# The scan's preparation as a stage of its own, one sequence ahead, in the gate and up banks

**Profiler page.** How to read it: one execution, slowest core, us unless ns; L and a number is a source line. 1 busy time by engine, 2 the same in 40 slices (tenths; PEclk the granted TensorE clock), 3 DMA queues, 4 the chain that set the end, 5 groups by cost and what they waited for, 6 DMA issues and landing times. The chain is left out here.

```text
span 4085.6 us, 81699 instructions
## 1 busy us (share of the span) xinstructions
PE 3666.8 (90%) x29740; PEld 2764.4 (68%) x29740; DVE 3519.3 (86%) x5974; ACT 3020.7 (74%) x5991; POOL 2700.2 (66%) x2163
## 2 busy tenths in 40 slices
PE   1689999999999999999999999999999999999986
PEld 0367766767766667776666776666777666677664
DVE  6489888889988888988888988988998888899884
ACT  1367887777887777788777778777778877777872
POOL 1456766776776667676666676666677667667644
PEclk9899999999999999999999999999999999999987
DMA  1000000000000000000000000000000000000000
GB/s 29 11 11 17 6 17 12 17 17 17 11 13 12 17 17 17 17 6 17 12 17 17 17 6 17 12 17 17 17 17 6 12 17 16 17 17 6 12 12 11
DMA packets 46452, 57.93 MB, mean 14 GB/s; under 512 B 7463, under 2 KB 41704, under 8 KB 46056
## 3 DMA queue, kind: packets, MB, share of 16 engines
q1 hardware_dynamic: 46056, 52.72, 3.9%
HBM read 19.16 MB, written 16.78 MB: 9 GB/s over the span
## 5 line engine op out<-in xcount | busy, mean ns | idle before, releaser
L803 DVE TENSOR_TENSOR_SCAN state<-w_ps,decay 128x512 f32<-128x512 f32 x1024 | 1211.4, 1211 | 31.2 <-PE w_ps L1192 20.1
L1126 PE MATMUL gu_ps<-wgu,qxT 128*128 128x352 f16 x6144 | 1064.1, 324 | 181.9 <-DVE hid L730 139.4
L1126 PEld LDWEIGHTS gu_ps<-wgu,qxT 128*128 128x128 f16 x6144 | 579.4, 100 | 616.9 <-DVE hid L730 188.3
L1192 PE MATMUL w_ps<-bdif,x_parts 128*128 128x129 f16 (+1 forms) x12288 | 846.5, 221 | 24.6 <-DVE state L803 21.1
L1192 PEld LDWEIGHTS w_ps<-bdif,x_parts 128*128 128x128 f16 x12288 | 767.2, 98 | 98.6 <-issue 53.2
L813 DVE SCALAR_TENSOR_TENSOR c_state<-state,inv_A,rep_ps 128x512 f32<-128x512 f32 x1024 | 726.4, 736 | 13.8 <-PE y_ps L1212 10.1
L1133 PE MATMUL td_ps<-wd,qhT 128*128 128x256 f32 x3072 | 728.6, 388 | 4.2 <-ACT qhT L926 4.2
L1005 ACT ACTIVATE decay<-dt,A_sb 128x512 f32<-128x512 f32 x1024 | 679.0, 714 | 4.9 <-DVE state L803 3.1
L995 ACT ACTIVATE bdif<-dif,B_tok 128x129 f16<-128x129 f16 x2048 | 637.3, 397 | 5.2 <-PE w_ps L1192 1.0
L1133 PEld LDWEIGHTS td_ps<-wd,qhT 128*128 128x128 f32 x3072 | 575.7, 194 | 78.5 <-ACT qhT L926 6.8
L926 ACT COPY qhT<-td_ps 128x256 f32<-128x256 f32 x768 | 282.0, 367 | 443.4 <-PE td_ps L1107 438.4
(11 more groups left out here) (143 smaller groups left out, 4275.5 us busy)
## 6 DMA issues: line engine op xcount, KB each, us to landing
x_in<-in_L_attn_x SPq DMA_DIRECT2D x32, 512.0 KB, 3.7
x_s<-x_a SPq DMA_DIRECT2D x32, 512.0 KB, 2.9
out<-x_out SPq DMA_DIRECT2D x32, 512.0 KB, 2.8
hid<-in_L_ffn_w_gate SPq DMA_DIRECT2D x1, 704.0 KB
bdif<-in_L_ffn_w_up SPq DMA_DIRECT2D x1, 704.0 KB
val<-in_L_ffn_w_down SPq DMA_DIRECT2D x1, 704.0 KB, 13.4
W_rBC<-in_L_attn_W_dt SPq DMA_DIRECT2D x1, 64.0 KB
W_dt_sb<-in_L_attn_W_dt SPq DMA_DIRECT2D x1, 64.0 KB
```

The source lines that it names most:

```text
L803: v.tensor_tensor_scan(state[:, n % 2, gi, :], w_ps[:, gi, :], decay[:, n % 2, gi, :], 0.0, ALU.add, ALU.mult).then_inc(state_ready.sem, 1)
L1126: last = te.matmul(gu_ps[:, m, 0:FH], qxT[:, t // 2, 4 * (t % 2) + xp * G + c], wgu[:, c, wp, a:a + FH], start=begin, stop=end)
L1192: last = te.matmul(w_ps[:, gi, t * P:t * P + wide], x_parts[:, xp, t, gi * P:(gi + 1) * P], bdif[:, n % NB, t, bp, 0:wide], start=(t, xp, ...
```

**Timings so far.**

| | before |
|---|---|
| median of 3 runs | 4089.68 us (4085.27 to 4096.99) |
| the profiled execution | 4087.75 us, span 4085.6 us, mean granted clock 0.962 |
| PE, TensorE matmuls, busy | 3666.8 us, 90% |
| DVE, VectorE, busy | 3519.3 us, 86% |
| ACT, ScalarE, busy | 3020.7 us, 74% |
| POOL, GpSimd, busy | 2700.2 us, 66% |
| scan instructions (L803, DVE) | 1024 of 1211 ns |

**Computes.**

```python
def ffn(x):                                   # weights 704 x 256, quantised in the same way as x
    gate, y = fp4_linear(x, w_gate), fp4_linear(x, w_up)
    return fp4_linear(silu(gate) * y, w_down)

def attn(x):                                  # N = 16 states, R = 64
    BC = x @ W_in + b_in
    Bm, Cm = BC[..., :N], BC[..., N:]
    dt = clip(softplus((x @ W_dt1 + b_dt1) @ W_dt2 + b_dt2), 1e-7, 1e6)
    tmp = A * dt[..., None]
    B_barX = expm1(tmp) / tmp * dt[..., None] * Bm[:, :, None, :] * x[..., None]
    h = scan over tokens of h = exp(tmp) * h + B_barX
    return sum(h * Cm[:, :, None, :], axis=-1) + D * x

x = x + 0.5 * ffn(layernorm(x))
x = x + attn(layernorm(x))
out = x + 0.5 * ffn(layernorm(x))
```

**Patch.** The preparation becomes stage R, for sequence `it` in iteration `it`, so one iteration ahead of its scan. It stands behind the end of A and behind the last gate and up matmuls of C (`C.gu7`), and works in the two banks of `gu_ps`. The values that it hands to the scan, `x_parts`, `B_tok`, `B_lo`, `C_parts` and `dt`, have two buffers each, taken by the parity of the sequence; the waits for their readers go two sequences back. The transposes of the next quantised input (`tx`), which also use `gu_ps`, wait for the last read of z. The matmul `k0` waits for the last scan step of the sequence before, where the transposes of B used to. The lists of all engines are reordered. The instructions of the preparation and their sizes stay as they are.

```diff
 
 ORDER = {
     "PE": """
-    A.gu0 A.gu1 A.gu2 S.xt0 A.gu3 S.rb0 A.gu4 S.bt0 A.gu5 S.z0 S.c0 S.k0 S.k1 A.gu6 S.e0 S.e1 S.w0 S.w1 A.gu7
-    A.ht0 A.ht1 C.tx0 A.ht2 S.w2 A.dn0 S.w3 S.w4 A.ht3 S.c1 S.p0 S.p1 A.ht4 S.w5 S.p2 A.ht5 S.c2 C.tx1 A.dn1
-    S.w6 S.w7 C.gu0 S.w8 S.w9 S.c3 S.p3 C.gu1 C.gu2 S.w10 S.p4 S.c4 C.gu3 S.p5 S.w11 S.p6 S.w12 A.ht6 S.p7 S.c5
-    C.gu4 S.w13 A.ht7 S.p8 S.w14 S.c6 A.ht8 S.p9 S.p10 S.w15 C.gu5 A.dn2 S.c7 S.p11 S.w16 A.ht9 S.p12 S.w17 S.c8
-    C.gu6 A.ht10 S.p13 S.p14 S.w18 S.w19 A.ht11 S.c9 C.gu7 S.p15 A.dn3 S.w20 S.w21 C.ht0 S.p16 S.p17 C.ht1 S.p18
-    S.p19 C.ht2 S.c10 S.w22 C.dn0 S.w23 S.w24 C.ht3 S.p20 S.p21 C.ht4 S.c11 S.w25 C.ht5 S.w26 C.dn1 S.w27 S.c12
-    C.ht6 S.p22 S.p23 C.ht7 S.w28 S.c13 C.ht8 S.p24 S.p25 C.dn2 S.w29 S.c14 C.ht9 S.p26 S.p27 C.ht10 S.w30 S.w31
-    C.ht11 S.c15 S.p28 C.dn3 N.tx0 N.tx1 S.p29 S.p30 S.p31
+    A.gu0 S.k0 S.c0 A.gu1 A.gu2 A.gu3 S.k1 A.gu4 S.w0 A.gu5 A.gu6 A.gu7 S.w1 S.e0 S.e1 S.w2 S.p0 S.w3 A.ht0 S.w4
+    A.ht1 S.p1 A.ht2 C.tx0 S.c1 A.dn0 S.w5 S.c2 A.ht3 S.p2 S.p3 A.ht4 S.w6 A.ht5 S.w7 C.tx1 A.dn1 S.p4 C.gu0
+    S.w8 S.w9 C.gu1 S.c3 C.gu2 S.w10 S.w11 S.c4 S.p5 A.ht6 C.gu3 S.p6 S.w12 S.w13 A.ht7 S.p7 S.p8 S.p9 S.c5
+    A.ht8 C.gu4 S.w14 S.w15 S.c6 C.gu5 A.dn2 C.gu6 A.ht9 S.p10 S.p11 S.c7 A.ht10 S.w16 S.w17 A.ht11 C.gu7 A.dn3
+    S.w18 S.w19 C.ht0 S.c8 S.p12 S.p13 S.p14 C.ht1 C.ht2 S.p15 S.p16 R.xt0 S.c9 S.w20 R.rb0 S.p17 S.p18 S.c10
+    R.bt0 S.p19 S.w21 S.w22 R.z0 C.dn0 S.w23 S.w24 C.ht3 S.c11 S.p20 S.p21 C.ht4 S.w25 S.w26 C.ht5 S.p22 S.c12
+    C.dn1 S.w27 C.ht6 S.p23 S.p24 C.ht7 S.w28 C.ht8 S.p25 S.c13 C.dn2 S.w29 S.c14 C.ht9 S.p26 S.w30 C.ht10 S.p27
+    S.w31 C.ht11 S.p28 S.c15 C.dn3 N.tx0 S.p29 N.tx1 S.p30 S.p31
     """,
     "DVE": """
-    S.ln0 A.hid0 C.ln0 A.hid1 A.am0 A.hid2 C.xa0 C.xa1 C.xs0 A.hid3 A.am1 A.qs0 C.xm0 S.cb0 A.hid4 S.tb0 S.sc0
-    A.qm0 S.k0 S.k1 A.hid5 S.dt0 A.hid6 A.am2 C.qy0 C.xm1 A.qm1 A.hid7 S.g0 A.am3 S.p0 S.g1 S.g2 A.res0 S.p1
-    S.g3 S.p2 S.p3 C.qy1 A.qs1 S.g4 S.g5 S.p4 S.g6 S.g7 S.p5 S.g8 C.hid0 S.g9 A.qm2 C.hid1 A.res1 S.p6 S.p7
-    C.am0 C.hid2 S.g10 S.p8 A.qm3 C.hid3 S.p9 C.am1 S.g11 S.g12 S.p10 S.p11 S.g13 C.qs0 C.hid4 S.p12 S.p13 S.g14
-    C.hid5 S.g15 C.qm0 A.res2 S.p14 S.p15 C.am2 S.g16 S.g17 S.p16 S.p17 C.qm1 C.hid6 S.g18 S.g19 S.p18 C.hid7
-    S.p19 C.am3 C.qs1 A.res3 S.g20 S.g21 N.ln0 S.p20 S.g22 S.p21 C.res0 C.qm2 C.qm3 S.g23 S.g24 N.xa0 S.p22
-    S.p23 S.g25 S.g26 C.res1 N.xa1 S.p24 S.p25 N.xs0 S.g27 S.g28 S.p26 S.p27 C.res2 N.xm0 N.xm1 S.g29 S.p28
-    S.p29 S.g30 S.g31 N.qy0 N.qy1 S.p30 S.p31 C.res3 S.y0
+    C.ln0 A.hid0 A.hid1 S.k0 C.xa0 C.xa1 A.hid2 C.xs0 A.am0 A.hid3 A.am1 S.k1 A.qs0 C.xm0 A.hid4 A.hid5 A.qm0
+    A.am2 A.hid6 S.g0 A.hid7 S.p0 S.g1 S.g2 C.qy0 A.qm1 S.p1 A.am3 C.xm1 S.g3 S.p2 S.p3 S.g4 A.res0 S.g5 C.qy1
+    A.qs1 S.p4 S.g6 S.g7 S.p5 C.hid0 A.qm2 A.res1 S.g8 C.hid1 S.g9 S.p6 S.p7 C.hid2 S.g10 S.g11 S.p8 C.hid3
+    A.qm3 S.p9 S.g12 S.g13 C.am0 S.p10 S.p11 C.am1 C.hid4 C.qs0 S.g14 S.p12 C.hid5 S.g15 C.qm0 A.res2 S.p13
+    C.hid6 C.am2 S.p14 S.p15 S.g16 S.g17 C.hid7 C.am3 C.qs1 A.res3 R.ln0 N.ln0 C.qm1 S.p16 S.g18 S.p17 S.g19
+    S.p18 S.p19 S.g20 R.sc0 R.tb0 C.qm2 R.cb0 N.xa0 N.xa1 S.g21 S.g22 S.p20 S.p21 C.res0 S.g23 S.g24 S.p22 S.p23
+    R.dt0 S.g25 C.qm3 S.g26 C.res1 S.p24 S.p25 N.xs0 S.g27 S.p26 S.p27 S.g28 C.res2 N.xm0 S.g29 S.p28 S.p29
+    N.xm1 S.g30 S.g31 N.qy0 N.qy1 S.p30 S.p31 C.res3 S.y0
     """,
     "ACT": """
-    A.gu0 A.gu1 S.ln0 A.gu2 C.ln0 S.xt0 A.gu3 C.ax0 S.rb0 A.gu4 S.xh0 A.ah0 A.gu5 S.b0 S.z0 A.gu6 A.ah1 C.ax1
-    A.gu7 S.d0 A.ht0 S.b1 A.ht1 S.d1 A.ht2 S.d2 S.d3 S.b2 S.b3 S.b4 A.ht3 A.ht4 C.tx0 A.ht5 S.d4 S.d5 S.d6 S.d7
-    S.d8 C.tx1 A.ah2 S.d9 S.d10 C.gu0 S.b5 C.gu1 S.b6 C.gu2 S.b7 S.b8 A.ah3 C.gu3 S.d11 S.d12 S.d13 S.d14 S.d15
-    A.ht6 C.gu4 A.ht7 S.b9 S.b10 A.ht8 S.b11 C.gu5 C.ah0 C.ah1 S.d16 S.d17 S.d18 S.d19 A.ht9 C.gu6 A.ht10 A.ht11
-    S.b12 C.gu7 S.b13 S.d20 S.d21 S.d22 C.ht0 C.ht1 C.ht2 C.ah2 S.d23 C.ah3 S.d24 S.d25 N.ln0 C.ht3 C.ht4 C.ht5
-    S.d26 S.b14 S.b15 S.d27 C.ht6 S.d28 C.ht7 C.ht8 N.ax0 N.ax1 S.d29 C.ht9 S.d30 S.d31 C.ht10 C.ht11 N.tx0
-    N.tx1
+    S.d0 A.gu0 A.gu1 C.ln0 A.gu2 S.b0 A.gu3 S.b1 S.b2 C.ax0 A.gu4 A.gu5 A.ah0 A.gu6 A.gu7 S.d1 S.d2 S.d3 S.d4
+    A.ah1 C.ax1 A.ht0 A.ht1 S.d5 A.ht2 S.b3 S.b4 S.b5 S.d6 A.ht3 S.d7 A.ht4 A.ht5 S.d8 S.d9 C.tx0 C.tx1 S.d10
+    S.d11 C.gu0 A.ah2 A.ah3 C.gu1 S.b6 S.b7 C.gu2 S.b8 A.ht6 C.gu3 S.d12 S.d13 S.d14 A.ht7 S.d15 S.d16 S.d17
+    C.gu4 A.ht8 S.b9 S.b10 C.gu5 S.b11 C.ah0 C.gu6 C.ah1 A.ht9 A.ht10 A.ht11 C.gu7 S.d18 S.b12 C.ht0 S.d19 S.d20
+    S.d21 C.ht1 R.ln0 C.ht2 C.ah2 R.xt0 R.xh0 S.d22 S.d23 R.rb0 N.ln0 S.b13 S.d24 R.z0 C.ht3 C.ht4 S.d25 C.ht5
+    C.ah3 S.d26 S.d27 S.b14 S.b15 C.ht6 C.ht7 C.ht8 S.d28 S.d29 S.d30 S.d31 N.ax0 C.ht9 C.ht10 N.ax1 C.ht11
+    N.tx0 N.tx1
     """,
     "POOL": """
-    S.ln0 C.ln0 C.xv0 C.xv1 A.mv0 S.bl0 S.bl1 A.mv1 C.mx0 S.xl0 A.mh0 A.qp0 A.mh1 S.bl2 A.qp1 C.mx1 S.bl3 A.mv2
-    A.mv3 S.bl4 S.bl5 S.bl6 S.bl7 A.mh2 A.qp2 A.mh3 S.bl8 S.bl9 C.mv0 C.mv1 A.qp3 C.mh0 S.bl10 C.qp0 C.mh1
-    S.bl11 S.bl12 C.mv2 C.mv3 S.bl13 N.ln0 C.qp1 C.mh2 S.bl14 C.qp2 C.mh3 N.xv0 N.xv1 C.qp3 S.bl15 N.mx0 N.mx1
+    C.ln0 S.bl0 S.bl1 S.bl2 C.xv0 C.xv1 A.mv0 C.mx0 A.mh0 A.mv1 A.qp0 A.mh1 S.bl3 A.qp1 C.mx1 A.mv2 A.mv3 S.bl4
+    S.bl5 A.mh2 A.qp2 S.bl6 S.bl7 A.mh3 S.bl8 S.bl9 S.bl10 C.mv0 C.mv1 A.qp3 C.mh0 C.qp0 S.bl11 S.bl12 C.mv2
+    R.ln0 N.ln0 C.mh1 C.qp1 R.xl0 C.mh2 C.mv3 C.qp2 S.bl13 S.bl14 S.bl15 C.mh3 N.xv0 N.xv1 C.qp3 N.mx0 N.mx1
     """,
 }
 
@@ -82,6 +82,11 @@
     def at(self, unit, n):
 
         return unit * self.per_unit + n
+
+
+def before(unit, n):
+
+    return unit >= n
 
...
-        x_parts = sb("x_parts", [P, 2, T, DM], F16)
+        x_parts = sb("x_parts", [P, 2, 2, T, DM], F16)
         B_hi = sb("B_hi", [P, T, N], F16)
-        B_tok = sb("B_tok", [P, T, N])
-        B_lo = sb("B_lo", [P, T, N], F16)
-        C_parts = sb("C_parts", [P, L], F16)
+        B_tok = sb("B_tok", [P, 2, T, N])
+        B_lo = sb("B_lo", [P, 2, T, N], F16)
+        C_parts = sb("C_parts", [P, 2, L], F16)
         CB = sb("CB", [ROW_B + N + 1, L])
         rBC = sb("rBC", [PR, L])
         soft = sb("soft", [P, G, L])
-        dt = sb("dt", [P, G, L])
+        dt = sb("dt", [P, 2, G, L])
...
             def take_B(seq):
                 dve.wait_ge(B_ps.sem, B_ps.at(seq, 1))
-                if not first(seq):
-                    dve.wait_ge(b_lo_ready.sem, b_lo_ready.at(seq - 1, N))
-                    dve.wait_ge(b_hi_ready.sem, b_hi_ready.at(seq - 1, N))
-                B_bank = w_ps[:, 0, 0:T * N].rearrange("p (t n) -> p t n", t=T)
+                if before(seq, 2):
+                    dve.wait_ge(b_lo_ready.sem, b_lo_ready.at(seq - 2, N))
+                    dve.wait_ge(b_hi_ready.sem, b_hi_ready.at(seq - 2, N))
+                B_bank = gu_ps[:, 1, 0:T * N].rearrange("p (t n) -> p t n", t=T)
                 v.tensor_copy(B_hi[:], B_bank).then_inc(B_ready.sem, 1)
                 dve.wait_ge(B_ready.sem, B_ready.at(seq, 1))
-                v.tensor_copy(B_tok[:], B_hi[:]).then_inc(B_ready.sem, 1)
-                v.tensor_tensor(B_lo[:], B_bank, B_hi[:], ALU.subtract).then_inc(B_ready.sem, 1)
+                v.tensor_copy(B_tok[:, seq % 2], B_hi[:]).then_inc(B_ready.sem, 1)
+                v.tensor_tensor(B_lo[:, seq % 2], B_bank, B_hi[:], ALU.subtract).then_inc(B_ready.sem, 1)
 
             def times_B(seq):
                 dve.wait_ge(r_ready.sem, r_ready.at(seq, 1))
-                v.scalar_tensor_tensor(CB[ROW_B:ROW_B + N, :], y_ps[ROW_C:PR, 0, :], b_C[ROW_B:ROW_B + N, :],
+                if not first(seq):
+                    dve.wait_ge(w_ready.sem, w_ready.at(seq - 1, G))
+                v.scalar_tensor_tensor(CB[ROW_B:ROW_B + N, :], gu_ps[ROW_C:PR, 0, :], b_C[ROW_B:ROW_B + N, :],
                                        rBC[ROW_B:ROW_B + N, :], ALU.add, ALU.mult).then_inc(CB_ready.sem, 1)
 
             def split_C(seq):
                 dve.wait_ge(r_ready.sem, r_ready.at(seq, 1))
-                if not first(seq):
-                    dve.wait_ge(rep_full.sem, rep_full.at(seq - 1, N))
-                v.tensor_scalar(C_parts[0:N, :], y_ps[ROW_C:PR, 0, :], b_C[0:N, :], None,
+                if before(seq, 2):
+                    dve.wait_ge(rep_full.sem, rep_full.at(seq - 2, N))
+                v.tensor_scalar(C_parts[0:N, seq % 2, :], gu_ps[ROW_C:PR, 0, :], b_C[0:N, :], None,
                                 ALU.add).then_inc(C_step.sem, 1)
                 dve.wait_ge(C_step.sem, C_step.at(seq, 1))
-                v.scalar_tensor_tensor(C_parts[2 * N:KC, :], y_ps[ROW_C:PR, 0, :], b_C[0:N, :], C_parts[0:N, :],
-                                       ALU.add, ALU.subtract).then_inc(C_step.sem, 1)
+                v.scalar_tensor_tensor(C_parts[2 * N:KC, seq % 2, :], gu_ps[ROW_C:PR, 0, :], b_C[0:N, :],
+                                       C_parts[0:N, seq % 2, :], ALU.add, ALU.subtract).then_inc(C_step.sem, 1)
 
```

(125 more changed lines are left out.)

26 lines of the change are left out of this document (13 added, 13 removed).

**After the run.** Run time went down by 2.4%.

| | before | after |
|---|---|---|
| median of 4 runs | 4090.75 us | 3992.12 us (3991.21 to 3994.46) |
| ratio | | 0.9759, 95% interval 0.9742 to 0.9776 |
| profiled span | 4085.6 us | 3990.6 us |
| PE busy, rest of the span | 3666.8, 418.8 us | 3641.7, 348.9 us |
| DVE busy | 3519.3 us | 3421.4 us |

A forecast was written before the change was run, and what follows sets the result against it. TensorE, busy 112.1 of 120 us, was taken to bound most of an iteration, except the head. Gaining 3.9 us in each of 31 iterations, about 120 us, gave 4090 - 120 = 3970 us, between 3880 and 4085 us.

The forecast's parts named there:

- TensorE's idle time at the head: At the head, where the preparation stands: TensorE idle 1.7, 0.8 and 2.9 us in the three slices shown.
- half of TensorE's idle time: Whole iteration: of 7.9 us TensorE idle about half, 3.9 us, is gained, about 120 us over 31 iterations.
- short waits for VectorE: Whole iteration: the rest of TensorE's 7.9 us idle stays, as VectorE at some 108 us has little slack.
- The upper bound: Whole iteration: with VectorE the only limit, 108.2 of 120 us, the gain is 31 times 11.8, about 370 us.
- no work leaves TensorE: Whole iteration: the change removes no work from TensorE, busy 112.1 of 120 us.
- the change removes no work from VectorE: Whole iteration: VectorE, busy 108.2 of 120 us, keeps all its work; the preparation only moves.
- table loads are of an engine that isn't the limit: ScalarE's silus: three table loads in place of five or so, 1.3 us each, on an engine that isn't the limit.
- The rival: Near the scan's end: preparation delays scan steps, TensorE idles 1 us more per iteration, 4120 us; chance of slower 0.14.

**Why the prediction was right, and which terms were mis-sized.**

The prediction was 3970 us, between 3880 and 4085; the kernel takes 3992.12 us, 98.6 us less than before where 120 were forecast. That forecast and time are only 22 us apart is in part luck: the one term of the sum was 50 us too large, and 25 us came from a term that the sum did not have.

**The main cause.** Before, the preparation of the scan stood between the gate and up matmuls at the start of each iteration (the head), where no scan step of the sequence could run, and over the run gate and up waited 139.4 us for VectorE to clear their banks. The head took 33.3 us on average and takes 18.6 us; 11.3 of the 14.7 us are given back in the rest of the iteration. Two parts of the gain were separated on the chip. With the preparation shrunk to 16 columns and without its table loads in both kernels, in place, the old kernel gains 82.7 us and the new one 42.5 us, so the same work costs 40 us less in its new place. How much of the 82.7 us is the softplus's table loads is open: with these loads alone taken from the old head the kernel gained 40 us. The two shrunk kernels then still differ by 59.5 us. That is the order of everything else, apart from what the chain of now small pieces still costs at the old head. The larger part is at the head too: with the preparation moved out and the old lists kept the head took 27.4 and, with the softplus placed in another way, 25.7 us, and only the new lists bring it to 18.6 us. Neither half gains alone: these two kernels took 4565.65 and 4479.16 us, and the new order with the preparation left at the head 4365.21 us. So the split of 40 and 59 us is one of the two kernels as they are, good to some 15 us, and no price that either half would fetch by itself. Which pieces of the new order bring the 59 us was not tried.

**Right: TensorE's idle time at the head is what can be gained.** Its waits ahead of gate and up fell from 181.9 to 26.1 us over the run.

**Mis-sized: half of TensorE's idle time, 3.9 us in each iteration, 120 us in all.** Outside its busy time TensorE had 418.8 us and has 348.9 us, which is 69.9 us or 2.3 us in each of 31 iterations. The prediction counted short waits for VectorE as what remains; they are larger than that: the sum over states, which never waited, now waits 75.7 us, and the transposes of h and the down matmuls 24 us more. One such gap is 2.4 us, where VectorE's list has the norm of the scan's input and that of the next feed-forward input between two scan steps, and VectorE waits 1.6 us for the load of the second. The upper bound that the prediction gave, some 370 us if VectorE became the only limit, was too high as well: TensorE's own 112.1 us of matmuls in 120 us leave at most 7.9 us of idle time in each iteration, 245 us in all.

**Missing from the sum: matmul time.** The prediction said that no work leaves TensorE and put its matmul time at no change. TensorE's busy time fell by 25.1 us, with 66.4 us less for gate and up. In the old head 12 of these matmuls took 3.64 us where others took 1.95 us, and the granted clock of the 6 us around them was 0.72 of full speed, so part of them ran at 1.2 in place of 2.4 GHz; in the 6 us ahead TensorE had been busy for 4.60 us:

```profile
2106.00:2112.00 6.00, 4.60 (x15) 1.85 (x15) 4.04 (x9) 4.28 (x10) 5.35 (x5) 1.00 0.00 0
2112.00:2118.00 6.00, 6.00 (x38) 3.59 (x37) 2.33 (x4) 5.92 (x8) 5.84 (x5) 0.72 0.00 0
```

In the stretch from 2000 to 2250 us the longest gate or up matmul is 501 ns before and 323 ns after. That the fuller head kept the clock up is argued, and the sum of the waits alone does not decide it: in the old kernel without the softplus's table loads gate and up waited 99.3 us in place of 181.9 and still took 1063.0 us. Other matmuls took more time than before, the transposes of the scan's input 21.7 us, the sum over states 10.0 and the down matmuls 9.3. With 25.1 us of this and 69.9 us of idle time the 95.0 us between the two spans are complete.

**Wrong: the change removes no work from VectorE.** No instruction went, but VectorE's busy time fell by 97.9 us. The two instructions of dt took 2421 and 1692 ns and take 1216 and 694 ns, 70.5 us in all, and the 128x88 scale 519 and now 217 ns. The first of the two before and after:

```profile
L787 DVE TENSOR_TENSOR dt<-dt,soft 128x1024 f32<-128x1024 f32 x32 | 77.5, 2421 | 98.5 <-ACT soft L978 98.5
```

```profile
L794 DVE TENSOR_TENSOR dt<-dt,soft 128x1024 f32<-128x1024 f32 x32 | 38.9, 1216 | 8.6 <-ACT soft L985 8.6
```

Before, the first dt instruction started while GpSimd was in a run of instructions. GpSimd:

```profile
2117.47 1.52 POOL L482 TENSOR_TENSOR grid<-val,magic 128x704 f16<-128x704 f32 x1
2119.13 2.18 POOL L488 TENSOR_TENSOR qh<-grid,scale 128x704 f32<-128x704 f16 x1
```

VectorE, at the same time:

```profile
2117.53 2.53 DVE L787 TENSOR_TENSOR dt<-dt,soft 128x1024 f32<-128x1024 f32 x1 [3.50 <-ACT soft L978]
2120.10 1.76 DVE L789 TENSOR_SCALAR dt<-dt 128x1024 f32<-128x1024 f32 x1
```

The grid instruction ended at 2118.99; 1.07 us later the dt instruction was done, about the 1.22 us that it takes alone. In its new place, at 2038.83 to 2040.77 us, GpSimd is idle. With two GpSimd instructions put there, dt took 1740 and 1669 ns and the kernel 40 us more (ratio to before 0.9847, 0.9803 to 0.9891), part of which may be the 115 us that GpSimd then works more. So part of the gain seems to pass through this, but it is no third part beside the two above: it lies in the place's share as far as it concerns dt, and in the order's share for the rest. That the scale became faster for the same reason was not tried. The Trainium skill, "SBUF — State Buffer", Who interferes with whom, says that a VectorE instruction with two SBUF inputs contends with a GpSimd instruction that reads SBUF, that one in a mode that uses two ports contends with GpSimd too, and that the instruction that came first then holds the shared ports for its whole length. These two timelines agree to some 0.15 us.

**Half right: table loads are of an engine that isn't the limit.** The prediction put the table loads that the change saves at nothing, as ScalarE is not the limit. The count was right: three for silu in an iteration in place of five or so, 254 loads in all in place of 345. In the old kernel the judgement holds for the second feed-forward pass, where 62 loads taken out, with the last two silus of the pass made exponentials, changed nothing that can be measured (ratio 0.9994, 0.9977 to 1.0011), and not at the head: with the softplus's exponential and logarithm there made identities the kernel took 40 us less, for 122 us of ScalarE. In the new kernel it fails: 128 loads more between silus, 164 us, cost 155 us, and the head grew from 18.6 to some 22 us. The head is now a chain of gate matmul, silu, hid and next gate matmul with little else to wait for. The Trainium skill, "ScalarE activation tables: per-element evaluation and per-set limits", What a function is on this engine, puts the distance of two functions in different sets at one load of 1283 ns; the trace has 1283 ns for each.

**The rival: the softplus delays the scan near the end.** It was given 4120 us and did not come. The delay is real, though: in the old lists the softplus in the tail stopped the scan for 9.4 us at a time, and VectorE waited 322.5 us for decays. With the softplus placed where decays were ready this fell to 16.4 us, but the kernel became only 86 us faster, so the rest of its loss has other waits behind it. In the changed kernel the lists have decays ready ahead of it, four scan steps stand before dt on VectorE, and VectorE's wait for the softplus is 8.6 us over the run, where it was 98.5 us.
